# Attention kernel on one core: all probabilities in half-precision parts, with a cast on ScalarE

## The chip, the core and the metric

The kernel runs on one core of a Trainium2 chip. The core has five engines that work beside one another, each through its own queue in order: TensorE (PE in the profile; PEld is its weight load), VectorE (DVE), ScalarE (ACT), GpSimd (POOL) and SyncE (SP), which issues the DMAs. Engines wait for one another through semaphores. The metric is device time in microseconds; the kernel before took 671.37 us, the median of three runs (671.35 to 672.66).

## What is computed

Eight sequences of 512 tokens, 128 wide, go through a layer norm, an attention block with 16 query heads over 8 key heads, a second layer norm and a spectral mixing, which is linear. The attention, cut to its core:

```python
x = _rmsnorm(tokens, norm_w)
q = (x @ Wq) ...; k, v = split(x @ Wkv)          # 16 query heads, 8 key/value heads, 64 wide
q = _mh_rmsnorm(q, q_gamma); k = _mh_rmsnorm(k, k_gamma)
sim = einsum('bhgid,bhjd->bhgij', q, k)
sim = tanh(sim / 50.0) * 50.0 * DH ** (-0.5)
sim = where(causal, neg, sim)
attn = softmax(sim, axis=-1)
out = einsum('bhgij,bhjd->bhid', attn, v)        # summed over g as well
```

## The kernel before

**Units.** The work of a batch (b, one of 8 sequences) is cut into 8 units k = 0..7, a pair of key heads and one query group each; q = 8b + k numbers them through. For a unit PE makes scores in three pieces (`scores`, u = 0, 1, 2; L370) into two PSUM tiles that alternate. ACT takes each by a tanh into `prob[q % 3]` (L720), 2560 columns, and then runs two exponentials over it in place, of 1792 and 768 columns (`exp`, L728). The first 1792 columns hold key tiles j = 0 and 1, the last 768 (from `P_HALF` on) key tiles 2 and 3. POOL masks the four diagonal places with four selects (`mask`, L914 for the first 1792 columns, L919 for the last 768).

**Values.** DVE splits the first 1792 columns into a half-precision part `p_hi` (`halves`, the cast at L1110) and a rest `p_lo` (the subtraction at L1112). PE multiplies them by the values (`values`): key tiles 0 and 1 in half precision, four matmuls each (both parts of the probability by both parts of the value, L395 and L397), key tiles 2 and 3 in f32 from `prob` itself (L402), which counts as two passes a product in the profile. The values of key tiles 0 and 1 are split on POOL (`v_halves`, L901 and L903), those of tiles 2 and 3 stay in f32 (`vs32`, L663). DVE then divides by the sums of the probabilities (`weigh`, L1119 to L1130), which frees `acc` for PE's next unit.

**Beside it.** For the batches ahead PE projects tokens (L317) and transposes queries and keys (L352), DVE sums squares (L1053), makes the inverse norms in a chain of 13 small instructions (L1075 to L1083) and normalizes (L1101), and ACT copies everything out of two PSUM banks in turn. For the batch behind, the heads are transposed (L411), copied by ACT (L682), projected (L422), and go through two norms and the mixing.

**Order.** Each engine has its order written out by hand in a function `iteration(b, ...)` with four loops i = 0..3, two units in each. On PE: scores of unit 2i, values of unit 2i - 2, scores, values of 2i - 1; on ACT the exponentials of a unit follow the tanh of the unit after it. `BANK_AT` numbers the uses of the two banks, and PE may write a bank only when ACT has copied its last use. Nothing else sets the order.

Of the kernel before, what the change touches and what calls it, by code (L numbers as in the profile page):

```python
# [15 lines left out]
FP16 = mybir.dt.float16  # L16
# [5 lines left out]
P = 128  # L22
# [18 lines left out]
HALF_J = 2  # L41
# [49 lines left out]
def build(nc, x, norm_w, wq, wkv, wout, q_gamma, k_gamma, w_real, w_imag, bias, dft, out):  # L91
# [3 lines left out]
    with ctx:  # L95
# [3 lines left out]
        def sem(name):  # L99
# [33 lines left out]
        vf = [sb(f"vf{i}", [P, KH, DH]) for i in range(HALF_J)]  # L133

        vs16 = [sb(f"vs16_{i}", [P, HALF_J, KH, 2 * DH + 2], FP16) for i in range(2)]
        vs32 = {t: [sb(f"vs32_{t}_{i}", [P, KH, DH + 1]) for i in range(3 if t == HALF_J else 2)]
                for t in range(HALF_J, T)}

        prob = [sb(f"prob{i}", [P, P_LEN]) for i in range(3)]
        p_hi = [sb(f"p_hi{i}", [P, P_HALF], FP16) for i in range(2)]  # L140
        p_lo = [sb(f"p_lo{i}", [P, P_HALF], FP16) for i in range(2)]
# [47 lines left out]
        v16_done = sem("v16_done")  # L189
        sq_done = sem("sq_done"); ssq_done = sem("ssq_done"); rn_chain = sem("rn_chain"); norm_done = sem("norm_done")  # L190
        s_done = sem("s_done"); tanh_done = sem("tanh_done"); exp_done = sem("exp_done")
        mask_done = sem("mask_done"); hi_done = sem("hi_done"); lo_done = sem("lo_done"); av_done = sem("av_done")
# [104 lines left out]
        def _(pe):  # L297
# [76 lines left out]
            def values(b, par, k):  # L374
# [4 lines left out]
                wait(pe, lo_done, q + 1)  # L379
                wait(pe, mask_done, 4 * (q + 1))  # L380
                if q == 0:
                    pe.wait_ge(m_step, 3)
                if k == 0:
                    wait(pe, v16_done, 2 * HALF_J * (b + 1))
                    for t in range(HALF_J, T):
                        wait(pe, *copied(*tile_use(b, t, 3)))
                for h in range(2):
                    head = 2 * (k // G) + h
                    for t in range(T):
                        o = acc[:, h, t * (DH + 1):(t + 1) * (DH + 1)]  # L390
                        for j in range(t + 1):
                            at = P_AT[j][h] + (t - j) * P
                            if j < HALF_J:
                                for part, pr in enumerate((p_hi, p_lo)):
                                    pe.matmul(o, pr[k % 2][:, at:at + P], vs16[par][:, j, head, 0:DH + 1],  # L395
                                              start=(j == 0 and part == 0), stop=False)
                                    mm = pe.matmul(o[:, 0:DH], pr[k % 2][:, at:at + P],  # L397
                                                   vs16[par][:, j, head, DH + 2:], start=False,
                                                   stop=(j == t and part == 1))
# [218 lines left out]
        def _(act):  # L618
# [32 lines left out]
            def v_copy(m, t, par):  # L651
# [3 lines left out]
                if t < HALF_J:  # L655
                    wait(act, v16_done, 2 * HALF_J * (m - 1) + 2 * (t + 1))
                    dst = vf[t][:]
                else:
                    bufs = vs32[t]
                    wait(act, av_done, UN * (m + 1 - len(bufs)))  # L660
                    dst = bufs[m % len(bufs)][:, :, 0:DH]
                wait(act, *written(*use))
                act.activation(dst, bank_of(*use)[:].rearrange("p (h d) -> p h d", d=DH), ACT.Copy,  # L663
# [59 lines left out]
            def exp(b, k):  # L723
# [3 lines left out]
                for part in (slice(0, P_HALF), slice(P_HALF, P_LEN)):  # L727
                    act.activation(prob[q % 3][:, part], prob[q % 3][:, part], ACT.Exp, bias=exp_bias[:, 0:1],  # L728
                                   scale=SOFTCLAMP * DH ** -0.5).then_inc(exp_done, 1)

            def iteration(b, par, post, late, prep, ahead):
                p, nb = b - 1, b + 1
                for i in range(PAIRS):
# [44 lines left out]
                    tanh(b, G * i + 1, 2)  # L778
# [551 lines left out]
```

## Time and profile before

| | |
|---|---|
| median of three runs | 671.37 us |
| the profiled execution | 672.9 us, its span 671.2 us |
| granted TensorE clock, mean over the span | 0.981 of full |
| PE, DVE, ACT, POOL busy, of the span | 93%, 78%, 78%, 48% |
| one batch, in the middle of the run | 77.7 us |

Busy time counts an engine's instructions, overlaps once. A row of a view gives start, duration, engine, line, operation, the tiles it writes and reads, and in brackets how long the engine had stood idle before it and whose end released it. Instructions of one engine overlap a little at their ends, and matmuls overlap much: to see what one costs its engine, one goes by the distance from start to start.

### The profile page before, as it was taken

How to read it: one execution, taken by the hardware profiler on the slowest of the kernel's cores; microseconds unless marked ns; L12 is line 12 of the kernel's file. 1: busy time of each engine (PE TensorE's matmuls, PEld its weight loads, DVE VectorE, ACT ScalarE, POOL GpSimd, SP SyncE). 2: the span in 40 equal slices, each digit the busy share in tenths (PEclk: the TensorE clock that was granted, in tenths of full speed). 3: DMA queues.
4: the chain of work that ended last, by engine and by line, in shares of the span. 5: the costliest groups of instructions: out<-in, count | busy, mean ns of one | idle time of the engine just before them, and what ended most of it. 6: DMA issues, size and time to landing. Idle time of an engine off the chain costs nothing.

```text
span 671.2 us, 15822 instructions
## 1 busy us (share of the span) xinstructions
PE 622.4 (93%) x6616; PEld 446.9 (67%) x6616; DVE 524.6 (78%) x945; ACT 522.8 (78%) x636; POOL 319.8 (48%) x419
## 2 busy tenths in 40 slices
PE   8879987999999999999999999999999998999985
PEld 6455555668665776667666676758766676768684
DVE  5966796686988778879788869797788788683886
ACT  4958883887888978887898878888888877787741
POOL 1541152246555646375463655556462455342643
PEclk9979996999999999999999999999999999999997
DMA  4000010000000100010000100001000100010001
GB/s 145 1 17 1 1 32 1 1 1 18 1 2 1 32 18 1 3 32 17 2 1 2 33 1 2 1 1 34 2 1 1 33 1 2 1 34 1 2 2 47
DMA packets 14736, 8.94 MB, mean 13 GB/s; under 512 B 705, under 2 KB 14282, under 8 KB 14666
## 3 DMA queue, kind: packets, MB, share of 16 engines
q1 hardware_dynamic: 14666, 7.94, 4.1%
q8 instruction: 52, 0.85, 0.5%
q14 instruction: 18, 0.15, 0.1%
HBM read 5.84 MB, written 2.10 MB: 12 GB/s over the span
## 4 chain that ended last, share of the span: by engine, by line
PE 55%; ACT 30%; DVE 9%; issue 4%; POOL 1%; POOLq 0%; ACTq 0%; DVEq 0%
PE bank L317 15%; PE score L370 13%; ACT prob L728 11%; ACT prob L720 9%; PE acc L402 7%; PE bank L352 5%; PE acc L395 4%; ACT sq L704 4%; PE acc L397 4%; PE bank L422 4%; DVE p_lo L1112 2%; ACT kT L673 2%; ACT late L682 1%; DVE p_hi L1110 1%; POOL prob L914 1%
## 5 line engine op out<-in xcount | busy, mean ns | idle before, releaser
L914 POOL TENSOR_SCALAR_AFFINE_SELECT prob<-prob 128x256 f32<-128x256 f32 x128 | 61.6, 505 | 297.8 <-ACT prob L728 297.8
L720 ACT ACTIVATE prob<-score 128x768 f32<-128x768 f32 (+1 forms) x192 | 160.8, 884 | 33.1 <-PE score L370 31.1
L370 PE MATMUL score<-qT,kT 64*128 64x512 f32 (+3 forms) x1024 | 165.9, 451 | 3.0 <-issue 2.0
L728 ACT ACTIVATE prob<-prob,exp_bias 128x1792 f32<-128x1792 f32 (+1 forms) x128 | 167.3, 1361 | 0.0
L395 PE MATMUL acc<-vs,p_hi 128*128 128x65 f16 x896 | 129.0, 193 | 8.3 <-issue 4.4
L402 PE MATMUL acc<-vs,prob 128*128 128x65 f32 x768 | 134.9, 285 | 0.0
L1112 DVE TENSOR_TENSOR p_lo<-prob,p_hi 128x1792 f16<-128x1792 f32 x64 | 132.4, 2069 | 2.2
L397 PE MATMUL acc<-vs,p_hi 128*128 128x64 f16 x896 | 128.8, 194 | 0.0
L397 PE MATMUL acc<-vs,p_lo 128*128 128x64 f16 x896 | 128.4, 194 | 0.0
L395 PE MATMUL acc<-vs,p_lo 128*128 128x65 f16 x896 | 128.2, 193 | 0.0
L370 PEld LDWEIGHTS score<-qT,kT 64*128 64x128 f32 x1024 | 85.4, 186 | 63.0 <-issue 36.2
L395 PEld LDWEIGHTS acc<-vs,p_hi 128*128 128x128 f16 x896 | 98.5, 110 | 24.5 <-issue 16.1
L919 POOL TENSOR_SCALAR_AFFINE_SELECT prob<-prob 128x256 f32<-128x256 f32 x128 | 112.0, 898 | 2.6
L317 PE MATMUL bank<-w_c,xT 128*128 128x512 f32 x224 | 110.7, 623 | 2.5 <-ACT qk L649 1.8
L402 PEld LDWEIGHTS acc<-vs,prob 128*128 128x128 f32 x768 | 106.7, 193 | 0.0
L1110 DVE CAST p_hi<-prob 128x1792 f16<-128x1792 f32 x64 | 76.0, 1188 | 26.4 <-POOL prob L914 26.3
L395 PEld LDWEIGHTS acc<-vs,p_lo 128*128 128x128 f16 x896 | 88.5, 99 | 0.0
L397 PEld LDWEIGHTS acc<-vs,p_hi 128*128 128x128 f16 x896 | 87.1, 97 | 0.2
L397 PEld LDWEIGHTS acc<-vs,p_lo 128*128 128x128 f16 x896 | 86.9, 97 | 0.0
L352 PE MATMUL bank<-ident,qk 128*128 128x128 f32 x384 | 59.4, 291 | 18.4 <-ACT kT L673 11.4
L317 PEld LDWEIGHTS bank<-w_c,xT 128*128 128x128 f32 x224 | 36.9, 191 | 56.9 <-issue 28.8
L352 PEld LDWEIGHTS bank<-ident,qk 128*128 128x128 f32 x384 | 43.4, 147 | 40.2 <-ACT kT L673 21.0
(145 smaller groups left out, 878.7 us busy)
## 6 DMA issues: line engine op xcount, KB each, us to landing
xin<-in_L_attn_tokens_dram SPq DMA_DIRECT2D x8, 256.0 KB, 2.8
xres<-in_L_attn_tokens_dram SPq DMA_DIRECT2D x8, 256.0 KB, 3.2
out_dram<-res SPq DMA_DIRECT2D x7, 256.0 KB, 2.4
prob<-in_L_attn_Wkv_dram SPq DMA_DIRECT2D x2, 256.0 KB, 4.3
prob<-in_L_attn_Wq_dram SPq DMA_DIRECT2D x1, 384.0 KB, 4.4
w_out<-in_L_attn_Wout_dram SPq DMA_DIRECT2D x1, 256.0 KB
out_dram<-res SPq DMA_DIRECT2D x2, 128.0 KB, 1.8
late<-dft_dram SPq DMA_DIRECT2D x1, 192.0 KB
```

The lines of the kernel that those rows point to most:

```text
L317: pe.matmul(bank_of(*use)[:], xT[:, t * P:(t + 1) * P], w_c[:, c * 512:(c + 1) * 512], start=True, stop=True).then_inc(written(*use)[0], 1)
L352: mm = pe.transpose(bank_of(*use)[:, t * P:(t + 1) * P], qk[par][:, t, (3 * i + k) * P:(3 * i + k + 1) * P], ident[:])
L370: mm = pe.matmul(s[:, h, at:at + N - j * P], kT[i % 2][rows, j * P:(j + 1) * P], qT[i % 2][rows, g, j * P:N], start=True, stop=True)
L395: pe.matmul(o, pr[k % 2][:, at:at + P], vs16[par][:, j, head, 0:DH + 1], start=(j == 0 and part == 0), stop=False)
L397: mm = pe.matmul(o[:, 0:DH], pr[k % 2][:, at:at + P], vs16[par][:, j, head, DH + 2:], start=False, stop=(j == t and part == 1))
L402: mm = pe.matmul(o, prob[q % 3][:, at:at + P], vs[:, head, :], start=False, stop=(j == t))
L720: act.activation(prob[q % 3][:, at:at + 2 * w].rearrange("p (g n) -> p g n", g=2), score[(UNITS * k + u) % 2][:, :, 0:w], ACT.Tanh).then_i ...
L728: act.activation(prob[q % 3][:, part], prob[q % 3][:, part], ACT.Exp, bias=exp_bias[:, 0:1], scale=SOFTCLAMP * DH ** -0.5).then_inc(exp_do ...
L914: gp.affine_select(out=blk, in_=blk, compare_op=ALU.is_ge, fill=0.0, base=0, pattern=[[0, 2], [1, P]], channel_multiplier=-1).then_inc(mas ...
L919: gp.affine_select(out=blk, in_=blk, compare_op=ALU.is_ge, fill=0.0, base=0, pattern=[[0, 2], [1, P]], channel_multiplier=-1).then_inc(mas ...
L1110: ve.tensor_copy(p_hi[k % 2][:], prob[q % 3][:, 0:P_HALF]).then_inc(hi_done, 1)
L1112: ve.tensor_tensor(p_lo[k % 2][:], prob[q % 3][:, 0:P_HALF], p_hi[k % 2][:], ALU.subtract)\
```

## The change

The f32 path of the values is dropped: all 2560 columns of the probabilities are split into `p_hi` and `p_lo`, and all four value tiles.

- On ACT a new function `hi_rest` casts the last 768 columns into `p_hi`. It waits for all four selects of the unit's mask. It stands behind the tanh pieces that follow the unit's exponentials: for odd units behind the first tanh piece of the second unit after it, for even units behind the third piece of the next unit.
- On DVE `halves` gets a second subtraction of 768 columns, which waits for `hi_rest`. `lo_done` counts two per unit.
- On PE `values` goes through the rows t first and the heads inside; it starts when the first part of `p_lo` is there and waits for the second ahead of t = 2. Each product is four half-precision matmuls. It no longer waits for the mask.
- ACT's tanh waits, for its `prob` buffer, for `p_lo` rather than for PE's values of three units before.
- On POOL `v_halves` splits one tile at a time, four per batch, behind the masks of loops 1, 2 and 3.
- From batch 2 on the inverse norms of a batch are made in one chain of double width in loop 1; the first normalization stands behind it, the second in loop 2, the third and fourth together in loop 3.

```diff
 P_HALF = 1792
-HALF_J = 2
...
-                wait(pe, lo_done, q + 1)
-                wait(pe, mask_done, 4 * (q + 1))
+                wait(pe, lo_done, 2 * q + 1)
...
-                for h in range(2):
-                    head = 2 * (k // G) + h
-                    for t in range(T):
+                for t in range(T):
+                    if t == 2:
+                        wait(pe, lo_done, 2 * q + 2)
+                    for h in range(2):
+                        head = 2 * (k // G) + h
...
-                            else:
-                                vs = vs32[j][b % len(vs32[j])]
-                                mm = pe.matmul(o, prob[q % 3][:, at:at + P], vs[:, head, :],
-                                               start=False, stop=(j == t))
...
             def tanh(b, k, u):
                 q = UN * b + k
                 if u == 0:
-                    wait(act, av_done, q - 2)
+                    wait(act, lo_done, 2 * (q - 2))
...
+            def hi_rest(b, k):
+                q = UN * b + k
+                wait(act, mask_done, 4 * (q + 1))
+                wait(act, av_done, q - 1)
+                act.copy(p_hi[k % 2][:, P_HALF:], prob[q % 3][:, P_HALF:]).then_inc(hi_rest_done, 1)
...
                     tanh(b, G * i, 2)
                     tanh(b, G * i + 1, 0)
+                    if i >= 1:
+                        hi_rest(b, G * i - 1)
+                    elif post:
+                        hi_rest(p, UN - 1)
...
                     tanh(b, G * i + 1, 1)
                     tanh(b, G * i + 1, 2)
+                    hi_rest(b, G * i)
...
-                    if prep and i == (1 if post else 2):
-                        v_halves(nb, 1 - par)
+                    if post and prep and i >= 1:
+                        for t in ((0, 1), (2,), (3,))[i - 1]:
+                            v_halves(nb, t, 1 - par)
...
-                ve.tensor_tensor(p_lo[k % 2][:], prob[q % 3][:, 0:P_HALF], p_hi[k % 2][:], ALU.subtract)\
-                  .then_inc(lo_done, 1)
+                ve.tensor_tensor(p_lo[k % 2][:, 0:P_HALF], prob[q % 3][:, 0:P_HALF], p_hi[k % 2][:, 0:P_HALF],
+                                 ALU.subtract).then_inc(lo_done, 1)
+                wait(ve, hi_rest_done, q + 1)
+                ve.tensor_tensor(p_lo[k % 2][:, P_HALF:], prob[q % 3][:, P_HALF:], p_hi[k % 2][:, P_HALF:],
+                                 ALU.subtract).then_inc(lo_done, 1)
...
                     if post and prep and i == 1:
                         sum_squares(nb, 3)
-                        normalize(nb, 1, 1 - par)
...
-                    if post and prep and i >= 2:
-                        normalize(nb, i, 1 - par)
+                    if post and prep and i == 2:
+                        normalize(nb, 1, 1 - par)
+                    if post and prep and i == 3:
+                        normalize(nb, 2, 1 - par)
+                        normalize(nb, 3, 1 - par)
...
                     if post and prep and i == 1:
-                        inverse_norms(nb, 1, 1 - par)
+                        inverse_norms(nb, 0, 1 - par)
+                        normalize(nb, 0, 1 - par)
...
-                    if post and ahead and i == 3:
-                        inverse_norms(b + 2, 0, par)
```

ScalarE's row in loop 1 of a middle batch, from the exponentials of unit 1 to the copies that free the banks for the transposes (L728 the exponentials, L704 the squares, L720 the tanh pieces, L682 the copies of the heads, L673 the keys), before:

```order
130 L728 ACTIVATE prob0<-prob0,exp_bias 128x1792
131 L728 ACTIVATE prob0<-prob0,exp_bias 128x768
132 L704 ACTIVATE sq<-qk0 128x1536
133 L720 ACTIVATE prob1<-score0 128x768
134 L720 ACTIVATE prob2<-score1 128x1024
135 L682 COPY late<-bank1 128x512
136 L682 COPY late<-bank0 128x512
137 L728 ACTIVATE prob1<-prob1,exp_bias 128x1792
138 L728 ACTIVATE prob1<-prob1,exp_bias 128x768
139 L720 ACTIVATE prob2<-score0 128x768
140 L720 ACTIVATE prob2<-score1 128x768
141 L682 COPY late<-bank1 128x512
```

And after, where the lines are numbered anew (L711 the exponentials, L687 the squares, L703 the tanh pieces, L665 the copies of the heads) and L718 is the new cast:

```order
140 L711 ACTIVATE prob0<-prob0,exp_bias 128x768
141 L687 ACTIVATE sq<-qk0 128x1536
142 L703 ACTIVATE prob1<-score0 128x768
143 L703 ACTIVATE prob2<-score1 128x1024
144 L718 CAST p_hi1<-prob0 128x768
145 L665 COPY late<-bank1 128x512
146 L665 COPY late<-bank0 128x512
147 L711 ACTIVATE prob1<-prob1,exp_bias 128x1792
148 L711 ACTIVATE prob1<-prob1,exp_bias 128x768
149 L703 ACTIVATE prob2<-score0 128x768
150 L703 ACTIVATE prob2<-score1 128x768
151 L718 CAST p_hi0<-prob1 128x768
```

Two casts stand in it now, one ahead of each pair of head copies.

VectorE's row in loop 3 of a middle batch, from one weighing (L1119, L1123) to the next, before (L1110 the cast, L1112 the subtraction):

```order
197 L1119 RECIPROCAL rden<-acc 128x8
198 L1123 TENSOR_TENSOR og0<-acc,rden 128x512
199 L1110 CAST p_hi1<-prob1 128x1792
200 L1112 TENSOR_TENSOR p_lo1<-prob1,p_hi1 128x1792
201 L1101 TENSOR_TENSOR qk0<-qk0,rn 128x1536
202 L1110 CAST p_hi0<-prob2 128x1792
203 L1112 TENSOR_TENSOR p_lo0<-prob2,p_hi0 128x1792
204 L1119 RECIPROCAL rden<-acc 128x8
```

And after (L1118 and L1122 the weighing, L1106 the cast, L1108 and L1111 the two subtractions, L1097 the normalization):

```order
196 L1118 RECIPROCAL rden<-acc 128x8
197 L1122 TENSOR_TENSOR og0<-acc,rden 128x512
198 L1106 CAST p_hi1<-prob1 128x1792
199 L1108 TENSOR_TENSOR p_lo1<-prob1,p_hi1 128x1792
200 L1111 TENSOR_TENSOR p_lo1<-prob1,p_hi1 128x768
201 L1097 TENSOR_TENSOR qk0<-qk0,rn 128x1536 x2
202 L1106 CAST p_hi0<-prob2 128x1792
203 L1108 TENSOR_TENSOR p_lo0<-prob2,p_hi0 128x1792
204 L1111 TENSOR_TENSOR p_lo0<-prob2,p_hi0 128x768
205 L1118 RECIPROCAL rden<-acc 128x8
```

Each `halves` is three instructions now, and both remaining normalizations stand between two of them, ahead of the second weighing.

## Rows read from the trace of the kernel before

**Rows 1.** First part of the page: busy time, share, instructions by engine.
```profile
PE 622.4 (93%) x6616; PEld 446.9 (67%) x6616; DVE 524.6 (78%) x945; ACT 522.8 (78%) x636; POOL 319.8 (48%) x419
```

**Rows 2.** Windows: length, busy us PE, PEld, DVE, ACT, POOL, clock; batch 3, its loops.
```profile
279.53:357.24 77.71, 75.12 (x818) 53.45 (x820) 64.02 (x114) 65.22 (x81) 42.36 (x51) 1.00 0.04 12
...
274.40:295.64 21.24, 20.51 (x197) 12.79 (x197) 18.77 (x45) 17.63 (x22) 9.22 (x14) 1.00 0.01 1
295.64:315.69 20.05, 19.60 (x234) 16.07 (x233) 16.06 (x18) 15.94 (x20) 13.47 (x17) 1.00 0.10 28
315.69:333.07 17.38, 16.68 (x190) 11.65 (x189) 12.69 (x27) 14.02 (x18) 7.44 (x10) 1.00 0.06 17
333.07:352.11 19.04, 18.32 (x201) 12.94 (x201) 16.50 (x28) 17.63 (x22) 12.24 (x12) 1.00 0.00 1
```

**Rows 3.** Waits from 279.53 to 357.24: us in total, times, longest us.
```profile
DVE p_hi L1110 <- POOL prob L914: 3.8, 3, 2.2
...
ACT qk L649 <- PE bank L317: 3.8, 7, 1.6
ACT late L687 <- PE bank L422: 3.1, 1, 3.1
```

**Rows 4.** Chain that ended last, in loop 1: start us, us, what.
```profile
298.60 2.50 ACT prob L728 x2
301.10 1.37 ACT sq L704
...
307.56 1.40 ACT prob L720 x2
308.97 0.48 ACT late L682
```

**Rows 5.** Timeline of PE, values: start us, us, engine, line, operation.
```profile
306.54 0.41 PE L402 MATMUL acc<-vs,prob 128*128 128x65 f32 x2
306.79 0.19 PE L395 MATMUL acc<-vs,p_hi 128*128 128x65 f16 x1
...
307.04 0.64 PE L402 MATMUL acc<-vs,prob 128*128 128x65 f32 x4
307.51 0.19 PE L395 MATMUL acc<-vs,p_hi 128*128 128x65 f16 x1
```

**Rows 6.** Groups by line and form: count, busy us, mean ns of one.
```profile
L728 ACT ACTIVATE prob<-prob,exp_bias 128x1792 f32<-128x1792 f32 x64 | 114.6, 1790 | 0.0
L919 POOL TENSOR_SCALAR_AFFINE_SELECT prob<-prob 128x256 f32<-128x256 f32 x128 | 112.0, 898 | 2.6
...
L728 ACT ACTIVATE prob<-prob,exp_bias 128x768 f32<-128x768 f32 x64 | 59.6, 932 | 0.0
...
L1101 DVE TENSOR_TENSOR qk<-qk,rn 128x1536 f32<-128x1536 f32 x28 | 49.2, 1756 | 0.0
...
L1123 DVE TENSOR_TENSOR og<-acc,rden 128x512 f32<-128x512 f32 x64 | 44.3, 692 | 2.2
...
L704 ACT ACTIVATE sq<-qk 128x1536 f32<-128x1536 f32 x28 | 41.4, 1479 | 0.0
...
L901 POOL CAST vs<-vf 128x512 f16<-128x512 f32 x16 | 25.5, 1592 | 0.1
```

**Rows 7.** Timeline and one line's view of POOL: selects disturbed and undisturbed.
```profile
288.20 3.48 POOL L919 TENSOR_SCALAR_AFFINE_SELECT prob<-prob 128x256 f32<-128x256 f32 x2
...
300.35 0.77 POOL L914 TENSOR_SCALAR_AFFINE_SELECT prob<-prob 128x256 f32<-128x256 f32 x2 [1.49 <-ACT prob L728]
...
L919 POOL TENSOR_SCALAR_AFFINE_SELECT prob<-prob x2: 1335/1761/2187, 288.2 to 289.5; 128x256 f32<-128x256 f32 x2
```

**Rows 8.** Timeline of DVE: cast and subtraction in the same two places.
```profile
288.18 1.09 DVE L1110 CAST p_hi<-prob 128x1792 f16<-128x1792 f32 x1 [0.95 <-POOL prob L914]
289.31 2.11 DVE L1112 TENSOR_TENSOR p_lo<-prob,p_hi 128x1792 f16<-128x1792 f32 x1
...
301.58 1.30 DVE L1110 CAST p_hi<-prob 128x1792 f16<-128x1792 f32 x1
```

More of the change, by code:

```diff
@@ L132, in build @@
         kT = [sb(f"kT{i}", [P, N]) for i in range(2)]
[L133 to L137, printed above, removed]
+        vf = [sb(f"vf{i}", [P, KH, DH]) for i in range(T)]
+        vs = [sb(f"vs{i}", [P, T, KH, 2 * DH + 2], FP16) for i in range(2)]
         prob = [sb(f"prob{i}", [P, P_LEN]) for i in range(3)]
-        p_hi = [sb(f"p_hi{i}", [P, P_HALF], FP16) for i in range(2)]
-        p_lo = [sb(f"p_lo{i}", [P, P_HALF], FP16) for i in range(2)]
+        p_hi = [sb(f"p_hi{i}", [P, P_LEN], FP16) for i in range(2)]
+        p_lo = [sb(f"p_lo{i}", [P, P_LEN], FP16) for i in range(2)]
         rden = sb("rden", [P, 2, T])
@@ L383, in values @@
                 if k == 0:
[L384 to L389 removed]
+                    wait(pe, v_done, 2 * T * (b + 1))
+                for t in range(T):
[3 more added lines that the diff above has]
+                        head = 2 * (k // G) + h
                         o = acc[:, h, t * (DH + 1):(t + 1) * (DH + 1)]
@@ L392, in values @@
                             at = P_AT[j][h] + (t - j) * P
[L393 to L399, printed above, removed]
-                            else:
-                                vs = vs32[j][b % len(vs32[j])]
-                                mm = pe.matmul(o, prob[q % 3][:, at:at + P], vs[:, head, :],
-                                               start=False, stop=(j == t))
+                            for part, pr in enumerate((p_hi, p_lo)):
+                                pe.matmul(o, pr[k % 2][:, at:at + P], vs[par][:, j, head, 0:DH + 1],
+                                          start=(j == 0 and part == 0), stop=False)
+                                mm = pe.matmul(o[:, 0:DH], pr[k % 2][:, at:at + P], vs[par][:, j, head, DH + 2:],
+                                               start=False, stop=(j == t and part == 1))
                 mm.then_inc(av_done, 1)
@@ L851, in _ @@
             for i in range(2):
-                gp.memset(vs16[i][:, :, :, DH:DH + 1], 1.0).then_inc(s_gp, 1)
-            for bufs in vs32.values():
-                for v in bufs:
-                    gp.memset(v[:, :, DH:DH + 1], 1.0).then_inc(s_gp, 1)
-            gp.wait_ge(s_gp, 8)
+                gp.memset(vs[i][:, :, :, DH:DH + 1], 1.0).then_inc(s_gp, 1)
+            gp.wait_ge(s_gp, 3)
             gp.sem_inc(s_const, 1)
@@ L936, in iteration @@
                         center_tokens(b + 2, par)
-                    if prep and i == (1 if post else 2):
-                        v_halves(nb, 1 - par)
+                    if post and prep and i >= 1:
+                        for t in ((0, 1), (2,), (3,))[i - 1]:
+                            v_halves(nb, t, 1 - par)
+                    if b == 0 and i >= 2:
+                        for t in (2 * i - 4, 2 * i - 3):
+                            v_halves(1, t, 1)
                     if post and i == 2:
@@ L944, in _ @@
             center_tokens(1, 1)
-            v_halves(0, 0)
+            for t in range(T):
+                v_halves(0, t, 0)
             batches(iteration)
@@ L1056, in inverse_norms @@
             def inverse_norms(m, part, par):
-                tiles = slice(0, T) if m == 0 else slice(2 * part, 2 * part + 2)
+                tiles = slice(2 * part, 2 * part + 2) if m == 1 else slice(0, T)
                 heads = slice(0, HEADS) if m else (slice(0, PAIR_HEADS), slice(PAIR_HEADS, HEADS))[part]
@@ L1064, in inverse_norms @@
                 r = rn[:, tiles, heads]
-                chain, step = 2 * m + part, 0
+                chain, step = (2 * m + part if m < 2 else m + 2), 0
                 def then(ins):
@@ L1071, in then @@
                     wait(ve, rn_chain, RN_STEPS * chain + step)
-                wait(ve, ssq_done, (1, T)[part] if m == 0 else T * m + 2 * part + 2)
+                wait(ve, ssq_done, (1, T)[part] if m == 0 else T * m + tiles.stop)
                 wait(ve, token_done, 2 * m + 1)
```

32 lines of the change are left out of this document (12 added, 20 removed).

## The prediction, made before the changed kernel was run

> **What bounds the kernel now.** The page's first part shows PE busy for 93% of the span, ACT and DVE for 78% each [rows 1]. The windows by batch show one period after the other: 77.7 us each for six batches in a row, of which number 3 stands in the rows, with PE at 75.1, ACT at 65.2, DVE at 64.0 [rows 2]. So I work one batch, number 3, out exactly and multiply. A batch is four loops over i; the same view cuts it where the scores of each loop start: 21.24, 20.05, 17.38 and 19.04 us [rows 2].
>
> The list of waits inside that batch tells why PE's 93% isn't a free prize. PE hardly waits. ACT idles 12.5 us (77.7 less 65.2), but most of that is waiting for what PE must do first anyhow: 3.1 us for the out projection, 3.8 us for the projections of queries and keys [rows 3], the rest for scores, values and transposes in small pieces. Real slack on ACT is what is left when it comes late: I put it at 3.5 us of the 12.5. And in loop 1 the chain of waits runs along ACT alone for 11 us, then 0.04 us later into PE's transposes [rows 4]: between 298.6 and 309.5 every microsecond put on ACT comes out at PE. Two score tiles and two banks are all that PE can run ahead by.
>
> **Part 1, PE: fewer passes.** Per unit 6 f32 products (12 passes, 768/64) become 24 half-precision ones. In the timeline one f32 product takes 306.54 to 306.79, 0.25 us, and two together 0.47; eight half-precision matmuls fill 306.79 to 307.04, 0.031 us each [rows 5]. Per unit the f32 part is 2 x (0.25 + 0.47) = 1.44 us, its replacement 24 x 0.031 = 0.74. Gain 0.70 a unit, 5.6 us a batch, 45 us in all if nothing else binds. The values of a unit go from 3.15 to 2.45 us.
>
> **Part 2, ACT: one more instruction per unit.** The cast of 768 columns has no row of before. The bounds: the exponential of 768 columns, 0.93 us [rows 6]; and, from the slope of the squares and exponential rows (1.48 us for 1536, 1.79 for 1792, 0.93 for 768, so some 0.84 ns a column), 1.48 less 768 x 0.84 = 0.83 us [rows 6]. Back to back instructions overlap by about 0.1 us (the two exponentials of 1.79 and 0.93 take 2.50 in the chain, [rows 4, 6]). I take 0.75 us on the queue, 6.0 us a batch: ACT's work goes from 65.2 to 71.2, more than its 3.5 us of slack.
>
> **Part 3, DVE.** A second subtraction of 768 columns. The normalization takes 1.76 us for 1536 columns, the weighing 0.69 for 512 [rows 6], so 1.04 ns a column; 1.76 less 768 x 1.04 = 0.96, and 0.9 on the queue: 7.2 us a batch. The two norm chains of 13 steps become one of double width, about 3 us less. DVE's work goes to 68.2 of 77.7; by itself that fits.
>
> **Part 4, GpSimd.** Two more value tiles split per batch, at 1.6 us the cast [rows 6] and no more than that for the subtraction, 2 x 3.2 = 6.4 us; it idles 35 us of a batch [rows 2], and they stand behind masks, with some 10 us until the next. Nothing.
>
> **Part 5, the new waits, which decide it.** ACT now waits in its queue for all four selects of a unit's mask; DVE, having made the first parts, waits for ACT's cast before it weighs the unit before; PE waits for DVE's weighing. What does the mask cost? Undisturbed, the selects start 1.8 us after the exponentials' start and take 0.77 us a pair (exponentials from 298.6, first pair from 300.35) [rows 4, 7]. But when DVE stands waiting for the first pair, its cast starts at 288.18 in the same moment as the second pair at 288.20, and then the second pair takes 3.48 us, to 291.68, which is 0.26 us after DVE's subtraction ended at 291.42 [rows 7, 8]. The first of the two took 1335 ns, the other 2187 [rows 7]: each outlasts one DVE instruction. In before that is harmless, as only PE wants those columns, and late. In after, ACT stands behind it.
>
> The Trainium skill states this sharing in "GPSIMD Engine Reference", section 1, Specifications: GpSimd's SBUF interfaces are shared with VectorE, with contention for two-port modes and for instructions with two SBUF inputs. "Advanced Engine Details and Errata", VectorE Performance Modes, Mode Summary, names only two-port instructions; read narrowly, the subtraction lets the select through; the sum by it is rival B's 689 us, by the first 753. The row of 2187 ns speaks for the first.
>
> With the collision, the mask is complete 2.6 + 3.5 = 6.1 us after the exponentials begin; they take 2.5, so ACT is held unless 3.6 us of other work stands between exponentials and cast. What stands there (0.70 us a tanh of 768 columns, 0.9 one of 1024, 1.37 the squares, 0.48 a copy, [rows 4]) is 1.6, 2.8, 3.0, 1.4, 1.6, 2.4, 1.6 and 1.9 us for the eight units. And does DVE stand waiting? In before it did at three of the eight units of this batch [rows 3]. In after PE's values end 0.7 us earlier, so DVE reaches the next cast about 0.25 us ahead of the mask at the first unit of loops 0 and 1, where it was 0.5 us behind (cast at 301.58, first pair done at 301.12 in loop 1, [rows 7, 8]); where ACT is late, it waits too. Once ACT is the slow one, DVE is always early: the collision feeds itself.
>
> **The batch laid out by hand**, with these durations and each engine's order:
> - Loop 0: the cast of the last unit waits to 9.0 us after the loop's start rather than to 7.0, ends at 9.75; the copies of four projections, which took ACT from 7.7 on, begin there; the next cast stalls 0.9 and ends at 19.9, and the transposes alternating with projections follow. 24.7 us against 21.2.
> - Loop 1: stalls of 0.7 and 2.3 us and two casts, all in front of the four copies that free the banks for the transposes [rows 4]; the second cast ends 17.7 us into the loop, the transposes begin at 18.3 (13.9 before), the out projection follows in full. 24.5 against 20.05.
> - Loop 2: work for both is light; stalls 0 to 1.7. 16.3 against 17.4.
> - Loop 3: DVE, behind ACT's cast, weighs late, and PE waits 2 to 4 us for it; the last cast stalls some 3 us behind DVE's two normalizations and the collision. 24.5 (23 to 27) against 19.0.
> Sum 90.0 (87 to 93), against 77.7: 12.3 us a batch. The same working with before's durations gave 21.3 us for loop 0, where the window has 21.24 [rows 2].
>
> **The total.** Batches 1 to 5: 5 x 12.3 = 61.5. Batch 0, where DVE is mostly late by itself, so that few masks collide, and PE waits for it anyway: +3 (0 to 6). Batch 6, without projections for b + 2: +9. Batch 7, base work only, with about 2.7 us for cast and stall at some units against 0.7 gained on PE: +8 (4 to 14). Sum 81.5. The profiled execution took 672.9, its span 671.2, the median of three runs is 671.4; I add to the last: 753 us.
>
> **Rivals.**
> - A, the above: 753, from 720 (a third of the collisions missed by 0.3 us) to 785 (93 us a batch).
> - B, the casts fall clear of the collision: DVE, with 7 us more work, is late by itself, the selects pass, and only ACT's extra 6.0 us against 3.5 of slack count: 80.2 us a batch, some 689 (680 to 705). For it: DVE now has 68 us of work; against: it is ACT that has more. The point of decision is whether DVE reaches its cast at least 0.4 us after the mask's first pair.
> - C, the other side: ACT's waits on PE shrink as PE gets faster, so that its 12.5 us take up the casts. PE alone would then give 77.7 - 5.6 = 72.1; ACT has 71.2 of work and the 3.1 for the out projection that PE's order forces, 74.3: 3.4 us less per batch, 648 us. It needs stalls of under 0.4 us a unit; three of eight units in loops 0 and 1 have 1.6 us or less of cover and fail that unless the mask comes undisturbed.
> - D, gain and loss even out within 0.2%: an accident between B and C.
>
> **How the numbers follow.** A 0.70, B 0.18, C 0.09, D 0.03. The range must reach B to leave out two tenths: 688 to 785. Faster by over 0.2% (what a measurement of this kernel can tell from no change) 0.09, same 0.02, slower 0.89.
>
> **What the profile of after would show.** PE's values at 2.45 us a unit; the cast's row at 0.83 to 0.93; selects of the second pair with a mean well over the 898 ns of before [rows 6] and ACT's idle time before the cast, released by GpSimd, of 6 us a batch or more (under A), near none (under B and C); DVE idle before the second subtraction, released by ACT, some 1.1 us a unit (under A); PE's transposes of loop 1 waiting 4 us for ACT's copy. PE busy falls to about 80%. Wrong would make it: a cover on ACT longer than I read, or selects that pass DVE's subtraction.

## The result, and the profile after

| | before | after |
|---|---|---|
| median | 671.96 us (671.35 to 672.66, 4 runs) | 784.66 us (784.25 to 785.81, 4 runs) |
| ratio, 95% interval | | 1.167 [1.164, 1.170] |
| the profiled execution | 672.9 us, span 671.2 | 784.25 us, span 782.4 |
| granted clock, mean | 0.981 | 0.922 |

The change costs 112.7 us. The forecast was slower, at 753 us, and the time lies at the upper end of its range, 688 to 785, with 0.3 us to spare. The sign and the kind of mechanism held, but 31 us are missing from the sum, and some of its terms came out right only together. Of all the runs told of here one, of the experiment b2, was in a slower state of the chip with a lower clock, and is left out of the figures.

The page of after: busy times, the granted clock in 40 slices, and the chain that ended last by engine.

```profile
PE 622.1 (80%) x7384; PEld 431.0 (55%) x7384; DVE 580.4 (74%) x931; ACT 572.5 (73%) x700; POOL 370.0 (47%) x446
...
PEclk9989997899999999999999999999999998899999
...
PE 36%; ACT 22%; DVE 18%; POOL 15%; issue 7%; DMA 1%; SPq 0%; ACTq 0%; POOLq 0%; DVEq 0%
```

The same chain in before:

```profile
PE 55%; ACT 30%; DVE 9%; issue 4%; POOL 1%; POOLq 0%; ACTq 0%; DVEq 0%
```

No engine is busy nearly all the time any more: PE fell from 93% [rows 1] to 80%, and POOL, 1% of the chain before, holds 15% of it. PE's busy time stayed at 622 us although the change takes passes away. The clock is why: the kernel x1 below runs the same 7384 matmuls at a mean clock of 0.983, and its PE is busy for 581 us.

Groups of after by form (count, busy us, mean ns of one, idle time ahead and its releaser), and the out projection in before:

```profile
L910 POOL TENSOR_SCALAR_AFFINE_SELECT prob<-prob 128x256 f32<-128x256 f32 x128 | 137.0, 1092 | 2.4
L718 ACT CAST p_hi<-prob 128x768 f16<-128x768 f32 x64 | 53.1, 829 | 44.4 <-POOL prob L910 44.2
L1111 DVE TENSOR_TENSOR p_lo<-prob,p_hi 128x768 f16<-128x768 f32 x64 | 74.3, 1160 | 25.6 <-ACT p_hi L718 25.6
L411 PE MATMUL bank<-w_out,late 128*128 128x128 f32 x224 | 32.7, 315 | 0.0
```

```profile
L422 PE MATMUL bank<-w_out,late 128*128 128x128 f32 x224 | 26.7, 277 | 0.2
```

The selects of the last 768 columns grew from 898 ns [rows 6] to 1092, the cast stands 44 us behind them, and DVE's new subtraction 26 us behind the cast. The out projection, which the change doesn't touch, went from 277 to 315 ns.

Waits of after over the whole run: us in total, times, longest.

```profile
ACT p_hi L718 <- POOL prob L910: 44.2, 32, 6.8
...
PE acc L389 <- DVE og L1122: 32.0, 11, 5.6
...
PE bank L348 <- ACT late L665: 29.9, 7, 4.3
...
DVE p_hi L1106 <- POOL prob L905: 25.9, 31, 2.7
DVE p_lo L1111 <- ACT p_hi L718: 25.6, 22, 1.2
```

Read upwards, this is the new chain: DVE waits for the first pair of selects 31 times, starts its cast beside the second pair, ACT's cast waits for that pair 32 times, and PE's transposes of loop 1 wait for the copies behind it, once in each of seven batches.

Batch 3 of after, cut where the scores of each loop start; columns as in [rows 2].

```profile
316.40:341.55 25.15, 21.81 (x220) 12.71 (x216) 18.62 (x37) 18.76 (x23) 11.51 (x18) 0.86 0.01 2
341.55:367.20 25.65, 19.72 (x258) 16.01 (x257) 17.25 (x26) 17.70 (x22) 12.57 (x12) 0.93 0.08 22
367.20:384.15 16.95, 16.25 (x219) 10.77 (x220) 11.58 (x17) 16.07 (x22) 7.28 (x10) 1.00 0.06 17
384.15:408.40 24.25, 18.15 (x225) 12.88 (x223) 23.29 (x32) 19.11 (x23) 13.89 (x15) 0.93 0.01 1
```

Together 92.0 us for 77.7: +3.9, +5.6, -0.4 and +5.2. Loop 1 shows the mechanism whole, in the timelines of POOL, DVE, ACT and PE from 354 us on (start us, us, engine, line, operation, idle before and releaser):

```profile
354.16 0.76 POOL L905 TENSOR_SCALAR_AFFINE_SELECT prob<-prob 128x256 f32<-128x256 f32 x2 [3.59 <-ACT prob L711]
354.98 3.47 POOL L910 TENSOR_SCALAR_AFFINE_SELECT prob<-prob 128x256 f32<-128x256 f32 x2
...
354.96 1.09 DVE L1106 CAST p_hi<-prob 128x1792 f16<-128x1792 f32 x1 [0.87 <-POOL prob L905]
356.08 2.10 DVE L1108 TENSOR_TENSOR p_lo<-prob,p_hi 128x1792 f16<-128x1792 f32 x1
359.35 1.69 DVE L1111 TENSOR_TENSOR p_lo<-prob,p_hi 128x768 f16<-128x768 f32 x1 [1.16 <-ACT p_hi L718]
...
358.49 0.83 ACT L718 CAST p_hi<-prob 128x768 f16<-128x768 f32 x1 [2.17 <-POOL prob L910]
...
359.10 1.12 POOL L894 TENSOR_TENSOR vs<-vf,vs 128x512 f16<-128x512 f32 x1
360.16 1.34 POOL L892 CAST vs<-vf 128x512 f16<-128x512 f32 x1
...
359.86 2.44 PE L348 MATMUL bank<-ident,qk 128*128 128x128 f32 x12 [4.27 <-ACT late L665]
362.10 4.74 PE L411 MATMUL bank<-w_out,late 128*128 128x128 f32 x32
```

The second pair of selects ends at 358.45, 0.27 us after the subtraction does, and the cast starts at 358.49. This is [rows 7, 8] once more, with ACT standing behind it. PE's transposes begin 18.3 us into the loop.

### The profile page after: what moved, and what is told of

Its sections match the earlier page's. It is cut to its first block, busy times and chain, and to the rows that moved or that the text cites. A ratio compares the mean times of both kernels' runs of the same rounds, so it can differ in the third digit from the quotient of the medians.

```text
span 782.4 us, 17491 instructions
## 1 busy us (share of the span) xinstructions
PE 622.1 (80%) x7384; PEld 431.0 (55%) x7384; DVE 580.4 (74%) x931; ACT 572.5 (73%) x700; POOL 370.0 (47%) x446
## 4 chain that ended last, share of the span: by engine, by line
PE 36%; ACT 22%; DVE 18%; POOL 15%; issue 7%; DMA 1%; SPq 0%; ACTq 0%; POOLq 0%; DVEq 0%
POOL prob L910 11%; PE bank L313 9%; ACT prob L711 8%; PE score L366 7%; PE bank L348 5%; DVE p_lo L1108 5%; PE acc L389 4%; ACT prob L703 4%; PE bank L411 4%; PE acc L391 4%; ACT p_hi L718 4%; POOL prob L905 3%; DVE p_hi L1106 3%; DVE p_lo L1111 3%; DVE qk L1097 2%
## 5 line engine op out<-in xcount | busy, mean ns | idle before, releaser
L905 POOL TENSOR_SCALAR_AFFINE_SELECT prob<-prob 128x256 f32<-128x256 f32 x128 | 58.0, 476 | 354.2 <-ACT prob L711 354.2
L389 PE MATMUL acc<-vs,p_hi 128*128 128x65 f16 x1280 | 174.8, 198 | 36.4 <-DVE og L1122 32.0
L703 ACT ACTIVATE prob<-score 128x768 f32<-128x768 f32 (+1 forms) x192 | 161.6, 881 | 52.2 <-PE score L366 48.9
L391 PE MATMUL acc<-vs,p_hi 128*128 128x64 f16 x1280 | 174.4, 199 | 0.0
L389 PE MATMUL acc<-vs,p_lo 128*128 128x65 f16 x1280 | 173.9, 198 | 0.0
L391 PE MATMUL acc<-vs,p_lo 128*128 128x64 f16 x1280 | 173.7, 198 | 0.0
L711 ACT ACTIVATE prob<-prob,exp_bias 128x1792 f32<-128x1792 f32 (+1 forms) x128 | 167.1, 1358 | 0.0
L389 PEld LDWEIGHTS acc<-vs,p_hi 128*128 128x128 f16 x1280 | 129.9, 101 | 56.0 <-DVE og L1122 38.0
L910 POOL TENSOR_SCALAR_AFFINE_SELECT prob<-prob 128x256 f32<-128x256 f32 x128 | 137.0, 1092 | 2.4
L1108 DVE TENSOR_TENSOR p_lo<-prob,p_hi 128x1792 f16<-128x1792 f32 x64 | 134.6, 2104 | 2.2
L313 PE MATMUL bank<-w_c,xT 128*128 128x512 f32 x224 | 125.3, 684 | 13.7 <-ACT qk L638 13.1
L389 PEld LDWEIGHTS acc<-vs,p_lo 128*128 128x128 f16 x1280 | 130.3, 102 | 0.0
L391 PEld LDWEIGHTS acc<-vs,p_hi 128*128 128x128 f16 x1280 | 128.5, 100 | 0.2
L391 PEld LDWEIGHTS acc<-vs,p_lo 128*128 128x128 f16 x1280 | 128.5, 100 | 0.0
L1106 DVE CAST p_hi<-prob 128x1792 f16<-128x1792 f32 x64 | 75.2, 1175 | 25.9 <-POOL prob L905 25.9
L1111 DVE TENSOR_TENSOR p_lo<-prob,p_hi 128x768 f16<-128x768 f32 x64 | 74.3, 1160 | 25.6 <-ACT p_hi L718 25.6
L1118 DVE RECIPROCAL rden<-acc 128x8 f32<-128x8 f32 x64 | 12.8, 200 | 101.5 <-PE acc L391 101.5
L718 ACT CAST p_hi<-prob 128x768 f16<-128x768 f32 x64 | 53.1, 829 | 44.4 <-POOL prob L910 44.2
```

Source lines behind the costliest of these rows:

```text
L313: pe.matmul(bank_of(*use)[:], xT[:, t * P:(t + 1) * P], w_c[:, c * 512:(c + 1) * 512], start=True, stop=True).then_inc(written(*use)[0], 1)
L389: pe.matmul(o, pr[k % 2][:, at:at + P], vs[par][:, j, head, 0:DH + 1], start=(j == 0 and part == 0), stop=False)
L391: mm = pe.matmul(o[:, 0:DH], pr[k % 2][:, at:at + P], vs[par][:, j, head, DH + 2:], start=False, stop=(j == t and part == 1))
L703: act.activation(prob[q % 3][:, at:at + 2 * w].rearrange("p (g n) -> p g n", g=2), score[(UNITS * k + u) % 2][:, :, 0:w], ACT.Tanh).then_i ...
L718: act.copy(p_hi[k % 2][:, P_HALF:], prob[q % 3][:, P_HALF:]).then_inc(hi_rest_done, 1)
L910: gp.affine_select(out=blk, in_=blk, compare_op=ALU.is_ge, fill=0.0, base=0, pattern=[[0, 2], [1, P]], channel_multiplier=-1).then_inc(mas ...
```

## The experiments

Each is compared with before, run on the same chip (medians 671.6 to 673.1); "period" is the length of a middle batch, 77.7 us before and 92.0 after. The text ahead of each result says what was expected of it. Four of the twelve expected ranges hold: those of b3, x1 (at its edge), e6 and e9. The other eight all lie below the measured time, by 2 to 32 us.

**e1: where does the mask's delay come from, and what is it worth?** In after, DVE starts its cast only when the whole mask is done, so the two can't meet:

```diff
                 q = UN * b + k
-                wait(ve, mask_done, 4 * q + 2)
+                wait(ve, mask_done, 4 * q + 4)
```

> The changed kernel, but DVE's cast of the first 1792 columns waits for all four selects of the mask rather than for two, so that GpSimd's second pair can't run beside it. Theory A (the collision of selects and DVE makes ACT's cast late): ACT's wait for the mask falls from 44 us to under 10, the second pair's mean from 1092 ns to near 500, DVE's wait for ACT's cast from 26 us to a few; each of DVE's early casts starts 0.8 us later. 700 us (685 to 725). Rival R1 (ACT's 64 casts cost by their own work, where they stand): at most 10 us less than 785, or even slower by the 0.8 us a unit.

741.1 us, ratio 1.105 [1.101, 1.110], period 85.3. Groups of this kernel:

```profile
L718 ACT CAST p_hi<-prob 128x768 f16<-128x768 f32 x64 | 53.6, 838 | 9.4 <-POOL prob L910 9.4
L910 POOL TENSOR_SCALAR_AFFINE_SELECT prob<-prob 128x256 f32<-128x256 f32 x128 | 50.3, 416 | 2.1
```

The selects fell from 1092 to 416 ns, the cast's wait from 44 to 9 us, and 43.5 us came back, though DVE now waits 54.5 us in all for the mask instead of 26. DVE's wait for ACT's cast, 25.6 us in after, is gone too. The collision is real, and all that hangs on it comes to 43.5 us. But 741 is not 700: most of the loss is not the collision.

**b1 and b2: the cast in the kernel before, without and with the mask.** In b1 the cast's place in ACT's order, is filled with a copy of 768 columns of a constant into a tile that nobody reads; in b2 the same copy reads the probabilities behind the mask (the second part of the cut is b2 against b1):

```diff
+            def rest_copy(b, k):
+                q = UN * b + k
+                wait(act, scrap_done, q)
+                act.copy(scrap[:], w_c[:, 0:P_LEN - P_HALF]).then_inc(scrap_done, 1)
...
-                act.copy(scrap[:], w_c[:, 0:P_LEN - P_HALF]).then_inc(scrap_done, 1)
+                wait(act, mask_done, 4 * (q + 1))
+                act.copy(scrap[:], prob[q % 3][:, P_HALF:]).then_inc(scrap_done, 1)
```

> The kernel before, plus ACT's 64 casts of 768 columns at the places of the change, but into a tile that nobody reads, from a constant tile, and without a wait for the mask. Work of ACT alone: 0.75 us each. Theory A: 6.0 us a batch against 3.5 of slack, so 671 + 6 x 2.5 + a few = 690 us (680 to 700). Rival R1: it holds most of the loss, 740 us or more. If PE's gain of 0.7 us a unit matters to the sum, this kernel lacks it, and is up to 45 us slower than one that had it.

> As the kernel with 64 added casts on ACT, but each reads the last 768 columns of its unit and waits for the unit's four selects, as in the change; nobody reads the result. Theory A: the wait adds the collisions that before has (DVE waited for the mask at 22 of 64 units) at up to 2.5 us each, so 15 to 50 us more than the one without wait, 720 us (705 to 740), with a wait of ACT for GpSimd of 15 us or more in the list. Rival R1: within 5 us of the one without wait.

702.2 us (1.047 [1.043, 1.051]), period 82.1; and 743.4 us (742.7 to 748.2 in three runs; 1.108 [1.104, 1.113]). The groups of the one and of the other:

```profile
L931 POOL TENSOR_SCALAR_AFFINE_SELECT prob<-prob 128x256 f32<-128x256 f32 x128 | 102.7, 826 | 2.4
...
L735 ACT CAST scrap<-w_c 128x768 f16<-128x768 f32 x64 | 53.7, 839 | 0.0
```

```profile
L932 POOL TENSOR_SCALAR_AFFINE_SELECT prob<-prob 128x256 f32<-128x256 f32 x128 | 107.1, 860 | 2.5
...
L736 ACT CAST scrap<-prob 128x768 f16<-128x768 f32 x64 | 53.4, 835 | 39.0 <-POOL prob L932 39.0
```

ACT's bare work costs 30 us, the wait for the mask some 41 more, close to what e1 gave back. The selects are disturbed about as much in both (826 and 860 ns) as before (898); what makes the disturbance dear is who stands behind it.

**b3: the norms.** Before, with the change's order of norms and normalizations:

```diff
-                        normalize(nb, 1, 1 - par)
...
-                    if post and prep and i >= 2:
-                        normalize(nb, i, 1 - par)
+                    if post and prep and i == 2:
+                        normalize(nb, 1, 1 - par)
+                    if post and prep and i == 3:
+                        normalize(nb, 2, 1 - par)
+                        normalize(nb, 3, 1 - par)
...
-                        inverse_norms(nb, 1, 1 - par)
+                        inverse_norms(nb, 0, 1 - par)
+                        normalize(nb, 0, 1 - par)
```

> The kernel before with the change's norms alone: one chain per batch from batch 2 on, and the normalizations at their new places, two of them together in loop 3. Theory A: DVE saves some 3 us a batch that nobody waits for, and two normalizations ahead of one cast may delay a unit's values by 1 us: 671 us, 667 to 680. Rival R2 (the new places of the normalizations cost): 3 us or more a batch, 690 us or more.

672.55 us, 1.0005 [0.9991, 1.0019]: nothing in the kernel before. Its effect beside the second subtraction has no run of its own.

**x1: PE's part alone.** After without `hi_rest` and without the second subtraction. The last 768 columns of both parts are zeros, so this kernel leaves the values of key tiles 2 and 3 out of its result; it only prices PE's work. The cut below leaves out the calls, the zeros and the changed waits (ACT's tanh waits for the mask instead):

```diff
-            def hi_rest(b, k):
-                q = UN * b + k
-                wait(act, mask_done, 4 * (q + 1))
-                wait(act, av_done, q - 1)
-                act.copy(p_hi[k % 2][:, P_HALF:], prob[q % 3][:, P_HALF:]).then_inc(hi_rest_done, 1)
...
-                wait(ve, hi_rest_done, q + 1)
-                ve.tensor_tensor(p_lo[k % 2][:, P_HALF:], prob[q % 3][:, P_HALF:], p_hi[k % 2][:, P_HALF:],
-                                 ALU.subtract).then_inc(lo_done, 1)
```

> The changed kernel without ACT's cast and DVE's second subtraction: the last 768 columns of both parts are zeros, written once at the start (some 2 us more there), so the values of key tiles 2 and 3 are left out of the sum, but PE does all the change's matmuls, GpSimd all value splits, DVE the one chain of norms. It prices what the f16 products are worth by themselves. Theory A: PE saves 5.6 us a batch, ACT with 65 us of work and 3.1 + some 6 of waits that PE's order forces caps it at about 74: 648 us (635 to 662). Rival R3 (PE wasn't what bound the kernel before, so the saving is worth nothing): 668 or more.

662.0 us, 0.985 [0.982, 0.987]. Its middle batch, columns as in [rows 2]:

```profile
347.98:423.62 75.64, 70.07 (x912) 48.02 (x912) 63.66 (x102) 64.99 (x82) 49.26 (x55) 1.00 0.03 9
```

PE's busy time fell by 5.05 us a batch (75.12 to 70.07), nearly the 5.6 worked out, but the batch got only 2.1 shorter: the other 3 turned into waits for ACT and DVE. So a split of the last columns that cost nothing at all would gain 10 us, 1.5%.

**x2: DVE's part alone.** x1, with what it leaves out, and a subtraction of 768 columns from constants per unit, waiting for nothing:

```diff
-                wait(ve, hi_rest_done, q + 1)
-                ve.tensor_tensor(p_lo[k % 2][:, P_HALF:], prob[q % 3][:, P_HALF:], p_hi[k % 2][:, P_HALF:],
-                                 ALU.subtract).then_inc(lo_done, 1)
+                wait(ve, scrap_done, q)
+                ve.tensor_tensor(scrap[:], w_c[:, 0:P_LEN - P_HALF], p_hi[k % 2][:, P_HALF:],
+                                 ALU.subtract).then_inc(scrap_done, 1)
```

> As the kernel with PE's part alone (662 us, key tiles 2 and 3 left out of the values), plus 64 subtractions of 768 columns on DVE at their places, from constant tiles into one that nobody reads, without a wait. DVE's work alone. Theory A: 0.9 us a unit on an engine that idles at most places, but ahead of the weighing: 675 us (665 to 690). Rival R4 (DVE's work is what costs; with both the cast and the subtraction on DVE it was 58 us more than 662): 695 or more.

694.3 us, 1.032 [1.029, 1.036]: 32 us over x1, which is what the rival R4 said. A wait of this kernel:

```profile
PE acc L388 <- DVE og L1113: 35.5, 14, 5.4
```

DVE is busy 84% here, not full, but it weighs late, and PE stands before its values.

**x3: ACT's cast alone, DVE's subtraction left out.** The low parts of the last 768 columns are zeros, and so left out of the result. PE waits for the cast ahead of t = 2:

```diff
-                        wait(pe, lo_done, 2 * q + 2)
+                        wait(pe, hi_rest_done, q + 1)
...
-                wait(ve, hi_rest_done, q + 1)
-                ve.tensor_tensor(p_lo[k % 2][:, P_HALF:], prob[q % 3][:, P_HALF:], p_hi[k % 2][:, P_HALF:],
-                                 ALU.subtract).then_inc(lo_done, 1)
```

> The changed kernel without DVE's second subtraction (the rest of p_lo is zero, written once, so the low parts of the last 768 columns are left out); ACT casts and waits for the mask, PE waits for that cast ahead of t = 2, DVE waits for nothing new. If the parts add, 662 for PE's part, 30 for ACT's work and 44 for its wait, as measured in the kernels with an added cast: 736 us (725 to 750), and the subtraction with its wait is the remaining 49 of 785. If the loss is mainly the interplay of ACT and DVE waiting for one another: 710 or less.

781.8 us, 1.162 [1.156, 1.167]: only 3 us under after, with a whole instruction per unit gone. The waits of this kernel:

```profile
ACT p_hi L718 <- POOL prob L912: 70.2, 46, 6.7
DVE p_hi L1108 <- POOL prob L907: 64.4, 43, 5.3
```

DVE, with less to do, stands waiting for the mask at 43 units instead of 31, so 46 casts stall instead of 32, and for 70 us instead of 44; the selects of the last columns take 1232 ns. What DVE saves, the collision seems to take back; x3 with the collision removed has no run. The costs don't add up as separate terms: neither the 736 us of the sum nor the 710 of the rival came.

**e5: does DVE's wait for ACT matter?** After with the second subtraction moved behind the next weighing, or behind the sums for odd units:

```diff
+            def halves_rest(b, k):
+                q = UN * b + k
                 wait(ve, hi_rest_done, q + 1)
...
+                    if i >= 1:
+                        halves_rest(b, G * i - 1)
+                    elif post:
+                        halves_rest(p, UN - 1)
                     halves(b, G * i)
...
+                    halves_rest(b, G * i)
```

> The changed kernel, with DVE's second subtraction moved behind what follows it: for even units behind the weighing of the unit before, for odd ones behind the sums, statistics and normalizations of the place. So DVE doesn't stand waiting for ACT's cast (26 us in the changed kernel), and the weighing that PE waits for comes 1 to 2 us sooner. ACT still waits 44 us for the mask. Theory A: most of the loss is ACT's, so 770 us (755 to 780). Rival R5 (the costly wait is DVE's for ACT's cast, since the weighing is queued behind it: PE waits 32 us for it): 745 or less.

796.7 us, 1.186 [1.183, 1.188], slower than after by 12 us:

```profile
ACT p_hi L718 <- POOL prob L910: 66.7, 44, 6.8
```

DVE's wait for the cast was gone (25.6 to 1.2 us), and with it, it seems, the delay that had let some masks pass: DVE now stands waiting for the mask at 37 units (31 in after), and 44 casts stall. PE also waits 43 us for the late second part. Which of the two makes the 12 us is not separated.

**e6 and e7: clear the collision by order.** In e6, after with `weigh` of the unit before ahead of `halves` of the even units; in e7, the same together with e1:

```diff
-                    halves(b, G * i)
                     if i >= 1:
...
                         weigh(p, UN - 1, post)
-                    else:
+                    halves(b, G * i)
+                    if i == 0 and not post:
```

> The changed kernel, with the weighing of each odd unit ahead of the next even unit's casts, not behind them. DVE's cast then comes 1 to 2 us later at these units, clear of the selects, and PE's wait for the weighing goes. Theory A: collisions at four of eight units vanish, PE's 32 us of wait for the weighing too: 735 us (715 to 755). Rival R1 (ACT's own work): 775 or more.

> The changed kernel with both mends: DVE's cast waits for the whole mask, and the weighing of odd units goes ahead of the casts of even ones. Each alone gave 43 and 32 us back. Both take the selects out of DVE's way, so they overlap; the second also frees PE from waiting for the weighing: 722 us (712 to 735) under theory A. If they do different things (R6), 709 or less.

752.1 us (1.119 [1.116, 1.121]), and 743.3 us (1.105 [1.101, 1.109]). The order alone gets back 32.6 of the 43.5 us, with the selects at 803 ns; on top of e1 it gets nothing. Both take away the same thing. The 70 us by which e1 and e7 are still slower than before are not this collision: ACT waits under 10 us for the mask in both.

**e2: the whole split on DVE.** After with the rest's cast on DVE, behind the whole mask, and none on ACT:

```diff
-                act.copy(p_hi[k % 2][:, P_HALF:], prob[q % 3][:, P_HALF:]).then_inc(hi_rest_done, 1)
...
+                wait(ve, mask_done, 4 * (q + 1))
+                ve.tensor_copy(p_hi[k % 2][:, P_HALF:], prob[q % 3][:, P_HALF:]).then_inc(hi_rest_done, 1)
                 wait(ve, hi_rest_done, q + 1)
```

> The changed kernel with the cast of the last 768 columns on DVE, behind its first subtraction, instead of on ACT. ACT has its old work and never waits for the mask; DVE gets 0.5 us a unit more and may wait 0.3 us for the collided selects. Theory A (ACT's place behind the mask is what costs): DVE at 72 to 75 of 77.7 us a batch becomes the bound: 670 us (655 to 690). Rival R4 (the second parts cost by DVE's work, whoever casts): 720 or more.

720.1 us, 1.072 [1.069, 1.075], the fastest with all the work in it, and still slower than before. It was expected at 670; the rival R4, by which DVE's work costs whoever casts, said 720 or more. DVE's own queue orders mask, casts and subtractions, so ACT stands behind no mask; DVE's work (86% busy) makes PE wait:

```profile
PE acc L389 <- DVE og L1112: 51.7, 17, 5.9
```

**e9: the clock.** After with transposes into a free score tile, 12, 20 and 10 of them, at three of the places where PE stands idle (the cut shows one call):

```diff
+            def filler(b, n, piece):
+                wait(pe, tanh_done, UNITS * UN * b + piece + 1)
+                for _ in range(n):
+                    pe.transpose(score[piece % 2][:, 1, 0:P], ident[:], ident[:])
...
+                            if post and i == 1:
+                                filler(b, 20, 10)
                             transposes(b, i + 1, par)
```

> The changed kernel with idle transposes of the identity on PE at three places of each batch where it waits 3 to 4 us: ahead of the second transposes of loop 0 (12), ahead of those of loop 1 (20), ahead of the first values of loop 3 (10), into a score tile that is free there. In the changed kernel the granted clock fell to 0.5 behind each of these idle stretches, four times a batch, and PE's matmuls there took up to twice as long. Theory C1 (that slower clock is 2 us a batch of the loss, the part that the prediction lacks): 770 us (762 to 778). C2 (the slow stretches lie beside ACT's and cost nothing): 783 or more.

775.1 us, 1.153 [1.149, 1.157], mean clock 0.954: 9.5 us back with more work on PE. It is a net figure, as ACT's wait for the mask grew from 44.2 to 49.9 us beside it.

## Why the prediction was right, and where not

**Right: sign and mechanism.** The collision of Part 5 is there as described. DVE starts its cast beside the second pair of selects, that pair takes 3.47 us (3.48 predicted), and ACT stands before its cast until then. e1 takes it away and 43.5 us come back. The prediction followed the broad reading of the Trainium skill ("GPSIMD Engine Reference", section 1, Specifications); "SBUF — State Buffer", section SBUF: two separate sides, says the same more sharply, that one of the two has the shared ports for a whole instruction and the other blocks. The select of 2184 ns beside a subtraction of 2105 ns agrees, and so does the other direction: DVE's second subtraction, 0.95 to 1.0 us when alone, took 1.69 at 359.35, beside POOL's splits of value tiles (359.10 and 360.16 in the timeline above). "Once ACT is the slow one, DVE is always early" held in its direction and not in its "always": DVE stands waiting for the mask at 31 of 64 units in after, against 22 in before. With less work ahead of its casts it is early more often, at 43 units in x3 and 37 in e5.

**Right in sum, wrong in parts: the batch laid out by hand.** Loops: 24.7, 24.5, 16.3 and 24.5 us predicted, 25.15, 25.65, 16.95 and 24.25 measured; 90.0 for 92.0. In loops 0 and 1 the stalls of three casts were put at 0.9, 0.7 and 2.3; measured:

```profile
334.71 0.83 ACT L718 CAST p_hi<-prob 128x768 f16<-128x768 f32 x1 [0.80 <-POOL prob L910]
...
350.60 0.83 ACT L718 CAST p_hi<-prob 128x768 f16<-128x768 f32 x1 [0.60 <-POOL prob L910]
```

and 2.17 above; the transposes of loop 1 were to begin 18.3 us in and did. But the 2.0 us at loop 0's first cast and the 3 at loop 3's last didn't come: ACT idles 3.6 us of batch 3 before its casts, not "6 or more", and DVE idles 1.2 us before its second subtraction at three units, not at each. At loop 0 PE's values ended late, under a granted clock of 0.50 to 0.69 from 316 to 320 us; DVE began its cast 0.5 us after the first pair of selects had ended, and the second pair passed undisturbed, in 0.77 us. In loop 3 the length came instead from DVE's 23.29 us of work in 24.25 and from PE, which waited 3.25 us for the weighing, as predicted (2 to 4), and then took 4.0 us rather than 2.45 for its values, most of them at half clock. The agreement of 2% in the period is in part luck.

**Wrong: the term "by itself that fits" (Part 3).** 68 us of DVE work in 77.7 doesn't fit for nothing: x2 charges it 32 us, 3.4 in a middle batch, since the new 0.9 us stand in front of the weighing for which PE waits. The layout by hand had such a wait in loop 3 alone. Share of busy time was the wrong measure; the place in the queue was the right one.

**Too large: the slack on ACT (Part 2).** The cast's price was right, 829 ns for bounds of 830 and 930. The slack was put at 3.5 us a batch; b1's period of 82.1 leaves 6.0 - 4.4 = 1.6. (The period is of b1's profiled execution, 707.3 us, the slowest of its four; by the median, 702.2, the slack could be up to 2.2.)

**Too large: PE's gain (Part 1).** 5.6 us of work, 45 in all, "if nothing else binds": 5.05 of work, 10 us of time. The values do take 2.45 us at full clock. Rival C (648) fell with it, since even x1, with no work added on ACT and DVE, takes 662. Rival B's figure, 689, fell too: without the collision it is 741.

**Missed: the clock.** The prediction made nothing of PE's idle stretches. Filling three of the four in a batch (e9) gave 9.5 us back.

**The parts of the sum.** From the ends of the batches: batches 0 and 1 together +27.2 us, so batch 0 about +13 for +3 (0 to 6); batches 2 to 5 +14.3 each for 12.3; batch 6 +16.0 for 9; batch 7 and the tail +10.7 for 8. Batch 0 was said to be covered because DVE is late there; yet its first cast

```profile
41.28 0.83 ACT L718 CAST p_hi<-prob 128x768 f16<-128x768 f32 x1 [6.81 <-POOL prob L910]
```

waits 6.8 us, the longest stall of the run, and PE waits 7.8 us once for DVE's normalization (L1097). The traces tell where this second wait comes from: it is 3.5 us in before, 3.0 in b3 with the new order of norms, 4.9 in x1, and 8.3 in x2, which adds to x1 only DVE's subtractions. So a DVE that is late already was no cover for batch 0; its new work came out at PE there.

**The parts by the runs.** From 672: PE's part -10 (x1), ACT's work +30 (b1), DVE's work +32 (x2 less x1), the collision +43.5 (e1). That makes 768; 17 us are left, which no run here separates, and they are in e1's 741 as well. The clock's 9.5 lie within them or within the others, as each of those was taken where the rest was absent, and x3 shows that such terms don't simply add. That stays open.

## What to carry to other kernels

Before work goes to another engine, look at who will stand behind a wait that is harmless today: the second pair of selects took 3.48 us in the kernel before too, and nobody minded until ACT's queue stood there. A gain on the busiest engine is worth only what the next two leave of it: 5 us a batch became 2 here, so measure the free part alone first (x1) and compare it with the price of the new work. And where two engines disturb each other when one arrives early, giving that one less to do can be worth very little: an explicit later start (e1) brought 43.5 us, less work (x3) 3.

## What the runs showed of the hardware

The granted clock. PE stands idle 4.27 us ahead of 359.86; the windows around it, of after (columns as in [rows 2]):

```profile
358.00:360.00 2.00, 0.14 (x1) 0.15 (x2) 0.84 (x2) 1.51 (x3) 1.91 (x3) 1.00 0.00 0
360.00:362.00 2.00, 1.92 (x12) 1.45 (x12) 1.93 (x4) 1.56 (x3) 1.92 (x3) 0.69 0.00 0
362.00:364.00 2.00, 2.00 (x11) 2.00 (x10) 1.90 (x5) 0.69 (x1) 0.70 (x1) 0.50 0.00 0
364.00:366.00 2.00, 2.00 (x20) 2.00 (x18) 1.76 (x8) 0.00 (x0) 0.00 (x0) 0.96 0.00 0
```

PE comes back to work, and the clock falls to 0.50, the 1.2 GHz level of its two (2.4 and 1.2). The 32 matmuls of the out projection take 4.74 us; this happens in four places of a batch, each behind an idle stretch (2.10, 2.86, 4.27 and 3.25 us). In e9, with transposes in the gap, the same place reads:

```profile
358.00:360.00 2.00, 1.79 (x14) 1.34 (x13) 1.93 (x4) 1.70 (x3) 1.92 (x2) 1.00 0.00 0
360.00:362.00 2.00, 2.00 (x20) 2.00 (x19) 1.83 (x7) 0.00 (x0) 0.00 (x1) 1.00 0.00 0
362.00:364.00 2.00, 2.00 (x17) 1.60 (x17) 1.76 (x8) 0.99 (x2) 0.00 (x0) 1.00 0.03 8
```

The Trainium skill has this in "TensorE: Matmul & The Clock Gate", Part 1: a gate sets the rate by how busy TensorE has been. The two tables agree. So a wait on PE can cost twice, once while it lasts and once after, at half the clock; 9.5 us of this kernel's 784.7 were got back by work that computes nothing.
